# The last five steps of a fused attention-and-experts pipeline as programs of their own, with masked evictions in place of the last head copies

**Trace summary.** How to read it: one execution, slowest core, us unless ns; L and a number is a source line. 1 busy time by engine, 2 the same in 40 slices (tenths; PEclk the granted TensorE clock), 3 DMA queues, 4 the chain that set the end, 5 groups by cost and what they waited for, 6 DMA issues and landing times.

```text
span 856.8 us, 22119 instructions
## 1 busy us (share of the span) xinstructions
PE 730.9 (85%) x7267; PEld 522.7 (61%) x7267; DVE 680.4 (79%) x2999; ACT 587.8 (69%) x1983; POOL 101.8 (12%) x365
## 2 busy tenths in 40 slices
PE   3978767888899999999999999999998777777673
PEld 1556545567767676767676767676766555555431
DVE  5439999989799999999999999999999972433231
ACT  2444879889888888888888888888888578321100
POOL 1000000101102020211111111111111111101000
PEclk9999988989999999999999999999999989988576
DMA  6305210202021212111111212121101010010000
GB/s 252 101 24 186 83 57 2 63 8 69 15 64 18 67 29 55 40 45 48 37 57 27 63 21 66 18 68 16 19 10 20 9 20 18 17 20 7 13 12 11
DMA packets 84269, 37.98 MB, mean 44 GB/s; under 512 B 77673, under 2 KB 80114, under 8 KB 81970
## 3 DMA queue, kind: packets, MB, share of 16 engines
q1 hardware_dynamic: 82704, 35.28, 15.9%
q10 hardware_dynamic: 1442, 1.19, 0.4%
HBM read 25.55 MB, written 4.46 MB: 35 GB/s over the span
## 4 chain that ended last, share of the span: by engine, by line
PE 53%; DVE 23%; ACT 7%; SPq 5%; issue 4%; DMA 2%; POOL 0%; POOLq 0%; DVEq 0%; ACTq 0%
DVE junk_v L1133 11%; PE quad_ps L611 8%; PE expert_ps L807 7%; PE quad_ps L625 7%; PE quad_ps L671 5%; PE z_ps L738 3%; PE z_ps L715 3%; SPq L484 3%; PE o_ps L684 2%; PE quad_ps L648 2%; PE z_ps L759 2%; ACT s_sb L931 2%; PE quad_ps L807 2%; PE z_ps L695 2%; PE z_ps L697 2%
## 5 line engine op out<-in xcount | busy, mean ns | idle before, releaser
L1133 DVE SCALAR_TENSOR_TENSOR junk_v<-s_sb,tau 128x257 bf16<-128x257 f32 x512 | 221.5, 480 | 1.1
L931 ACT ACTIVATE s_sb<-s_sb,neg 128x257 f32<-128x257 f32 x256 | 133.4, 536 | 5.0 <-POOL neg L523 4.7
L923 ACT ACTIVATE junk_a<-s_sb,neg 128x257 bf16<-128x257 f32 x256 | 128.4, 504 | 5.4 <-DVE neg L1167 5.4
L611 PE MATMUL quad_ps<-ctx_sb,wk 128*128 128x257 f32 x448 | 112.7, 396 | 6.8 <-ACT s_sb L894 6.8
L1087 DVE MAX8 top<-s_sb 128x8 f32<-128x257 f32 x256 | 96.2, 412 | 21.2 <-ACT s_sb L894 21.2
L1133 DVE SCALAR_TENSOR_TENSOR junk_v<-s_sb,low 128x257 bf16<-128x257 f32 x256 | 109.6, 482 | 0.6
L807 PE MATMUL expert_ps<-f_w_exp,f_xt 128*128 128x512 f32 x192 | 97.8, 633 | 0.5 <-ACT f_xt L975 0.5
L611 PEld LDWEIGHTS quad_ps<-ctx_sb,wk 128*128 128x128 f32 x448 | 85.5, 201 | 19.4 <-ACT s_sb L894 6.9
L625 PE MATMUL quad_ps<-wv,ctx_sb 128*128 128x256 f32 x352 | 87.7, 392 | 0.6 <-ACT a_t L902 0.6
L902 ACT ACTIVATE a_t<-quad_ps 128x512 f32<-128x512 f32 x128 | 69.6, 602 | 22.4 <-PE quad_ps L671 22.2
L671 PE MATMUL quad_ps<-ident,s_sb 128*128 128x128 f32 x512 | 71.5, 286 | 13.0 <-issue 6.2
(11 more groups left out here) (177 smaller groups left out, 1298.0 us busy)
## 6 DMA issues: line engine op xcount, KB each, us to landing
ctx_sb<-in_ctx_t SPq DMA_DIRECT2D x16, 1028.0 KB, 5.2
x_sb<-in_x SPq DMA_DIRECT2D x4, 512.0 KB, 5.7
queries<-q_t SPq DMA_DIRECT2D x4, 512.0 KB, 3.1
q_bd<-queries SPq DMA_DIRECT2D x128, 16.0 KB, 1.9
f_w_exp<-in_w_exp SPq DMA_DIRECT2D x1, 2048.0 KB
al_wide<-al_t SPq DMA_DIRECT2D x128, 1.0 KB
o_t<-o_sb SPq DMA_DIRECT2D x128, 16.0 KB, 2.6
f_bd<-f_q SPq DMA_DIRECT2D x128, 16.0 KB, 1.9
```

The source lines that it names most:

```text
L611: mm = nc.tensor.matmul(key_bank(g, m)[:, 0:LK], wk[:, c, m * P:(m + 1) * P], ctx_sb[:, g % 2, b, c, :], start=(c == 0), stop=(c == NC - 1))
L923: nc.scalar.activation(junk_a[:, r % JUNK, :], s_sb[:, g % 3, r // T, r % T, 0:LK], ACT.Relu, bias=neg4[:, g % 2, r:r + 1], accum_out=f4[: ...
L931: ins = nc.scalar.activation(row, row, ACT.Relu, bias=neg5[:, g % 2, r:r + 1], accum_out=weight_sum[:, g % 2, r:r + 1])
L1133: newton.post(v.scalar_tensor_tensor(junk_v[:, r % JUNK, :], row, t[:, 0, r:r + 1], row, ALU.is_gt, ALU.mult, accum_out=total[:, 0, r:r + 1]))
```

**Old kernel.**

| | before |
|---|---|
| median of 3 runs | 860.61 us (857.64 to 861.76) |
| the profiled execution | 858.59 us, span 856.8 us |
| TensorE (PE) busy | 730.9 us, 85% of the span |
| VectorE (DVE) busy | 680.4 us, 79% |
| ScalarE (ACT) busy | 587.8 us, 69% |
| GpSimd (POOL) busy | 101.8 us, 12% |

**Computes.**

```python
def layernorm(x): ...                # no affine part, eps 1e-5
# x: (64, 32, 256), ctx: (64, 257, 256), 16 heads of 16 channels, 8 experts, float32
x = x + xattn(layernorm(x), ctx)     # q, k, v projections with biases; scores * 0.25;
                                     # sparsemax over the 257 keys; @ v; @ Wo + bo
x = x + attn(layernorm(x))           # causal self-attention over the 32 rows of a batch, softmax; @ W_proj.T + b_proj
x = x + ffn(layernorm(x))            # probs = softmax(x @ router_w.T + router_b)
                                     # y_all = x @ expert_w[e].T + expert_b[e] for all 8 experts
                                     # out = y_all[argmax(probs)] * max(probs)
return x
```

**Modification.** The pipeline's common step now ends at k = 15. Steps 16 and 17 (`TAIL`) and the three behind them are written out for every engine, with an order of pieces of their own, and the tables of bank uses are numbered in that order. In the last groups the head copies by DMA fall away: from group 13 on for the cross-attention's output (`MASKED_OUT`), from 12 on for the self-attention's output (`MASKED_ATTENDED`), from 14 on for its queries (`MASKED_QUERIES`). There ScalarE's eviction multiplies each part by a mask per partition (half_mask, q_scale, with masked biases), so that the other heads' rows are zero, and the projection takes four matmuls over the masked halves in place of two over the gathered tile. The queries' eviction takes eight activations in place of two. From group 14 on `attend` writes the bank of `o_ps`, which is free by then. The gate-weighted expert biases of a late group are added behind three or four pairs of experts in place of two, the store of such a group waits for them, and the flag is read in between. The masks are made once, in step 1, by six small VectorE instructions.

```diff
-STEPS = range(-1, NG + 5)
+STEPS = range(-1, NG)
+TAIL = range(NG, NG + 2)
+END = NG - 1
 FREE_BANKS = NG - 6
+MASKED_OUT, MASKED_ATTENDED, MASKED_QUERIES, FREE_ATTEND = NG - 3, NG - 4, NG - 2, NG - 2
...
+def uses_of_bank(steady, tail, end):
+
+
+    uses = []
+    for steps, pieces in ((STEPS, steady), (TAIL, tail)):
+        for k in steps:
+            uses += [(name, k - behind) for name, behind in pieces if there(k - behind)]
+    return uses + list(end)
+
+
+ACT_ORDER = uses_of_bank(
+    (("last", 2), ("gates", 5), ("probs", 4), ("attend", 4), ("turn_first", 3), ("qk", 3), ("values", 3), ("turn_second", 4), ("scores", 3)),
+    (("probs", 4), ("turn_first", 3), ("qk", 3), ("attend", 4), ("values", 3), ("last", 2), ("gates", 5), ("scores", 3), ("turn_second", 4)),
+    (("probs", END - 1), ("turn_first", END), ("qk", END), ("values", END), ("scores", END), ("gates", END - 2), ("turn_second", END - 1),
+     ("probs", END), ("gates", END - 1), ("turn_second", END), ("gates", END)))
+DVE_ORDER = uses_of_bank(
+    (("route", 5), ("y", 3), ("bias", 5), ("proj", 4), ("scores", 3)), (("y", 3), ("route", 5), ("proj", 4), ("bias", 5), ("scores", 3)),
+    (("y", END), ("route", END - 2), ("proj", END - 1), ("scores", END), ("bias", END - 2), ("route", END - 1), ("proj", END),
+     ("bias", END - 1), ("route", END), ("bias", END)))
...
+DVE_USES = {use: n for n, use in enumerate(DVE_ORDER)}
+
+
+def bias_after(g):
+
+    return 2 if g < NG - 5 else 3 if g == END else 4
...
+                for k in TAIL:
+                    if k - 3 < MASKED_QUERIES:
+                        spread_queries(k - 3)
+                    spread_last(k - 2)
+                    store(k - 5)
+                for g in (END - 2, END - 1, END):
+                    store(g)
                 sp.wait_ge(stored[0], NG // 2 * 16)
                 sp.wait_ge(stored[1], NG // 2 * 16)
...
                 def project(g):
-                    pe.wait_ge(o_in, (g + 1) * (16 * P // DH))
+                    if g < MASKED_OUT:
+                        pe.wait_ge(o_in, (g + 1) * (16 * P // DH))
+                    else:
+                        pe.wait_ge(o_copied, g * G + G)
                     pe.wait_ge(al_in, (g + 1) * (16 * G * NC))
                     dve_room("y", g)
-                    for c in range(NC):
-                        nc.tensor.matmul(dve_ps[:, 0:D], o_t[:, c, :], wo[:, c, :], start=(c == 0), stop=False)
+                    if g < MASKED_OUT:
+                        for c in range(NC):
+                            nc.tensor.matmul(dve_ps[:, 0:D], o_t[:, c, :], wo[:, c, :], start=(c == 0), stop=False)
+                    else:
+                        for c in range(NC):
+                            for j in range(2):
+                                nc.tensor.matmul(dve_ps[:, 0:D], out_half(c, j), wo[:, c, :], start=(c == 0 and j == 0), stop=False)
                     for c in range(NC):
                         mm = nc.tensor.matmul(dve_ps[:, 0:D], al_wide[:, g % 4, c, :], u_sb[:, c * G + g // 4, :], start=False,
                                               stop=(c == NC - 1))
...
-                    pe.wait_ge(bd2_in, (g + 1) * (16 * P // DH))
-                    if there(g - 1):
-                        act_kept("turn_second", g - 1)
-                    else:
-                        act_kept("values", g)
+                    if g < MASKED_QUERIES:
+                        pe.wait_ge(bd2_in, (g + 1) * (16 * P // DH))
+                    pe.wait_ge(act_bank_emptied, ACT_BEFORE_SCORES[g])
                     dve_room("scores", g)
...
-                    act_room("attend", g)
+                    if g < FREE_ATTEND:
+                        act_room("attend", g)
+                        at_ps, made = act_ps, act_bank_made
+                    else:
+                        pe.wait_ge(o_copied, NG * G)
+                        if g > FREE_ATTEND:
+                            pe.wait_ge(attend_kept, g - FREE_ATTEND)
+                        at_ps, made = o_ps, attend_made
...
-                    mm.then_inc(act_bank_made, 1)
+                    mm.then_inc(made, 1)
...
-                    for c in range(NC):
-                        mm = nc.tensor.matmul(dve_ps[:, 0:D], o2_t[:, c, :], w_proj[:, c, :], start=(c == 0), stop=(c == NC - 1))
+                    if g < MASKED_ATTENDED:
+                        for c in range(NC):
+                            mm = nc.tensor.matmul(dve_ps[:, 0:D], o2_t[:, c, :], w_proj[:, c, :], start=(c == 0), stop=(c == NC - 1))
+                    else:
+                        for c in range(NC):
+                            for j in range(2):
+                                mm = nc.tensor.matmul(dve_ps[:, 0:D], attended_half(c, j), w_proj[:, c, :], start=(c == 0 and j == 0),
+                                                      stop=(c == NC - 1 and j == 1))
                     mm.then_inc(dve_bank_made, 1)
...
-                    if k == NG + 2:
-                        pe.wait_ge(least_made, 1)
-                        pe.wait_ge(o_copied, NG * G)
-                        nc.tensor.transpose(o_ps[0:1, 0:P], least[:, :], ident[:, :]).then_inc(flag_turned, 1)
+                for k in TAIL:
+                    old, first, second, third = k - 2, k - 3, k - 4, k - 5
+                    project(first)
+                    route(third)
+                    experts(third, 0)
+                    turn(old, 1, 0)
+                    turn(old, 1, 1)
+                    turn_probs(second)
+                    output(old, 0)
+                    turn_first(first)
+                    turn(old, 2, 0)
+                    turn(old, 2, 1)
+                    project_queries(first)
+                    output(old, 1)
+                    experts(third, 1)
+                    attend(second)
+                    turn(old, 3, 0)
+                    turn(old, 3, 1)
+                    output(old, 2)
+                    project_values(first)
+                    experts(third, 2)
+                    turn_last(old)
+                    output(old, 3)
+                    project_out(second)
+                    turn_gates(third)
+                    if there(old + 1):
+                        turn(old + 1, 0, 0)
+                        turn(old + 1, 0, 1)
+                    gate_biases(third)
+                    experts(third, 3)
+                    self_scores(first)
+                    turn_second(second)
+                project(END)
+                route(END - 2)
+                experts(END - 2, 0)
+                turn_probs(END - 1)
+                turn_first(END)
+                experts(END - 2, 1)
+                attend(END - 1)
+                project_queries(END)
+                experts(END - 2, 2)
+                project_out(END - 1)
+                project_values(END)
+                experts(END - 2, 3)
+                self_scores(END)
+                turn_gates(END - 2)
+                turn_second(END - 1)
+                gate_biases(END - 2)
+                route(END - 1)
+                experts(END - 1, 0)
+                turn_probs(END)
+                experts(END - 1, 1)
+                attend(END)
+                experts(END - 1, 2)
+                project_out(END)
+                turn_gates(END - 1)
+                gate_biases(END - 1)
+                experts(END - 1, 3)
+                pe.wait_ge(least_made, 1)
+                pe.wait_ge(attend_kept, NG - FREE_ATTEND)
+                nc.tensor.transpose(o_ps[0:1, 0:P], least[:, :], ident[:, :]).then_inc(flag_turned, 1)
+                turn_second(END)
+                route(END)
+                experts(END, 0)
+                experts(END, 1)
+                turn_gates(END)
+                experts(END, 2)
+                gate_biases(END)
+                experts(END, 3)
 
             @block.scalar
             def _(act):
@@ -903,9 +1038,23 @@
...
                 def keep_output(g, b):
                     act.wait_ge(o_made, g * G + b + 1)
-                    if b == 0 and g:
-                        act.wait_ge(o_in, g * (16 * P // DH))
-                    nc.scalar.activation(o_sb[:, b::G, :], o_ps[:, 0:P].rearrange("p (c n) -> p c n", c=NC), ACT.Copy).then_inc(o_copied, 1)
+                    if g < MASKED_OUT:
+                        if b == 0 and g:
+                            act.wait_ge(o_in, g * (16 * P // DH))
+                        nc.scalar.activation(o_sb[:, b::G, :], o_ps[:, 0:P].rearrange("p (c n) -> p c n", c=NC), ACT.Copy
+                                             ).then_inc(o_copied, 1)
+                    else:
+                        if b == 0 and g == MASKED_OUT:
+                            act.wait_ge(masks_made, 1)
+                            act.wait_ge(o_in, g * (16 * P // DH))
+                        elif b == 0:
+                            act.wait_ge(dve_bank_made, DVE_USES["y", g - 1] + 1)
+                        for j in range(2):
```

(220 more changed lines are left out.)

19 lines of the change are left out of this document (13 added, 6 removed).

**Outcome.** New time over old: 0.9749, so faster.

The kernel with the change took 837.44 us (837.05 to 839.71) against 859.18 us (857.64 to 861.76) before: a ratio of 0.9749, 95% interval 0.9716 to 0.9783, or 21.7 us less. The profiled execution has a span of 835.4 us, against 856.8.

What follows compares the result with a forecast made beforehand. The prediction took the run-out's chain of waits through the head copies as the bound: about 45 us of copies removed, less 10 us of added mask work, gives 35 us, so 825 us, range 808 to 842.

Steps and rivals of the forecast that it cites:

- The copies bound the run-out: Run-out from 700 us: head copies' issues and landings are 28.5% of 157 us, about 45 us of chain, nearly all removed.
- The masks' work, 10 us: ScalarE and TensorE in the run-out: masked evictions and doubled projections add at most 15 us, perhaps 10 on the chain.
- With little lost or won in the new order: Reordered pieces of the last steps: little lost or won, so the gain stays 45 - 10 = 35 us.
- second limit: TensorE, 740 to 820 us: 22 us idle, perhaps 15 more around; beyond that only a better clock helps.
- The clock: TensorE's granted clock, 0.57 to 0.83 from 760 us on, holds better with gaps closed, and experts take less.
- The other side: Written-out orders put a waiting piece ahead of the chain's own, clock stays 0.57: about 866 us; slower had chance 0.03.

**Why the prediction was nearly right, and what was mis-sized.**

Two terms first. The run-out is the stretch from VectorE's last combination of experts in the common steps to the kernel's last combination; it took 148.2 us before and 124.4 us with the change. The chain of waits is the profile's chain of work that ended last, in which each piece follows what released it.

**The main cause.** The change took 21.7 us off (837.4 against 859.2 us) because in the last five steps the eight-DMA head copies and the old order of TensorE's pieces went together. Neither does it alone: with the masked evictions in the old order the kernel took 852.4 us, 4.0 us less than before (ratio 0.9953, interval 0.9912 to 0.9994), and with the new orders and all copies put back 877.4 us, 20.5 us more (ratio 1.0239). In the new orders the masks are worth about 42 us (ratio 1.0239 to 0.9749). The four run-outs, by what TensorE did in them (us; "head copies" are its waits for them, "gates" the waits of its turn of the experts' gates, which VectorE makes, and "keys" those for ScalarE's eviction of the keys):

| | run-out | busy | head copies | gates | keys | granted clock |
|---|---|---|---|---|---|---|
| before | 148.2 | 108.5 | 16.1 | 12.1 | 2.5 | 0.82 |
| masks, old order | 144.8 | 111.2 | 2.0 | 12.8 | 7.1 | 0.85 |
| copies, new orders | 165.2 | 118.0 | 33.1 | 0.9 | 0 | 0.73 |
| the change | 124.4 | 104.6 | 0 | 0.9 | 1.1 | 0.90 |

The masks end the waits for copies; the new orders end those for the gates, which stood ahead of each output projection in the old program. That the orders gain by these waits is read from the traces; no run changed that piece alone.

**The copies bound the run-out.** Right in direction, too high in price. The prediction priced the copies by their share of the chain of waits, 45 us; piece by piece they are 51.6 us of it. But TensorE stood still for them for only 16.1 us of the run-out before. In the rest it worked on experts, turns and outputs that stood ahead of the copies' consumers in its program, or waited for the gates, and the chain, which follows the wait that ended last, puts that time down to the copy.

**The masks' work, 10 us.** About right. With six of the eight activations of the queries' eviction and half of the doubled projections left out, the change ran 1.1% faster, 9.5 us; the added pieces of the two other masked evictions are not in this.

**"With little lost or won in the new order": the step that failed.** The prediction took 45 - 10 = 35 us from the copies and the masks, and nothing from the order. Measured, the copies' going in the old order gave 4.0 us net, and the new orders then gave 17.5 us (ratio 0.9953 to 0.9749). One term was far too large and another, put at nothing, was most of the gain; that the sum came out 12 us from the measured time, and inside the stated range, is in part luck. The prediction also counted about 37 us of idle TensorE as a second limit, which was well sized (39.7 us in the run-out), but 35 us would have closed nearly all of it: 19.8 us stayed, nearly all in waits for VectorE and ScalarE. The run-out's gain of 23.8 us is 19.9 us less idle time of TensorE and 3.9 us less busy time.

Part of the work that had run beside the copies also came onto the chain: the experts held 19.2 us of the run-out's chain before, 36.0 with the masks in the old order and 26.9 with the change. With half of the experts of the last five groups left out, the masks' gain grew from 4 to 15 us in the timed runs (12 by the spans), while in the traces of those runs the two savings were 9.2 and 13.7 us, so the size of this part is uncertain.

In two of the five steps the change won nothing against the kernel before: from one output projection to the next steps 16 and 17 took 34.3 and 35.0 us before, 34.8 and 34.5 us after. One reason was tried: the scores waited for a PSUM bank that the gate biases left only behind the fourth pair of experts. With the scores put ahead of that pair, and the biases ahead of its combination, the kernel took 828.5 us, 0.8% or 6.7 us less than the change; the second of the two steps fell to 30.6 us, and what lies behind it by 2.6 us. What holds the first one at 34.7 us was not tried; in its trace ScalarE is on most of the chain from 703 to 725 us.

**The clock.** Right. It was to hold better with the gaps closed, and the mean granted clock of the run-out rose from 0.82 to 0.90; with the copies in the new orders, where TensorE waited 33.1 us for copies, it was 0.73. The same pair of experts (two matmuls, four records) takes 3.4 to 3.7 us where the granted clock was at or near 0.50 (1.2 GHz) and 1.7 to 1.9 us where it was 1.00 (2.4 GHz). The Trainium skill ("TensorE: Matmul & The Clock Gate", section "HAM oscillation — how this bites in real kernels") tells of a kernel whose waits for DMAs kept sending the array back to the slow clock; these three run-outs agree, with 0.73, 0.82 and 0.90 where TensorE was idle for 47.1, 39.7 and 19.8 us.

**The other side.** The prediction's way to a slower kernel, 866 us in place of 825, was a waiting piece put ahead of the chain's own while the clock stays low. Such a piece was there (the scores that wait for the bank), but it cost 6.7 us at most and not 41, and the clock rose.

**What to carry to other kernels.**

Price a transfer that you remove by the time that the next engine stands still for it in its own program, not by its length on the chain of waits: here 16 us against 52. Then ask what that engine waits for next. Here the waits for the gates stayed at 12 to 13 us until the order changed, and the wait behind the eviction that replaced a copy grew from 2.5 to 7.1 us. An order that suits short waits can be worse than the old one while the waits are long (20.5 us here), so the two changes are judged together. The Trainium skill ("Perfetto Trace Analysis", section "Optimization Strategies") likewise has one look at what keeps the matmul engine idle, and here TensorE's idle time accounts for 19.9 of the run-out's 23.8 us. And check a wait against the program before it is priced: 3.3 us that the trace put down to a DMA were a wait for the gates.

**What the runs showed of the hardware.**

A head copy of eight small DMAs (16 KB each) costs 0.58 to 0.63 us of issue for each, now and then 1.0 to 2.0 us for one, and the last lands 1.9 to 3.2 us after; a whole copy took 6.4 to 7.7 us. The masked eviction of the queries takes 0.36 us for each of its eight parts, 2.90 us, against 0.62 us for two plain ones. Taking 18.5 us of TensorE's work out of the run-out before left the timed median as it was (ratio 1.0028), while in its profiled execution the run-out was 9.2 us shorter. Over its ten executions the mean granted clock had a median of 0.931, against 0.951 for the kernel with the whole work; whether that took the saving back, no run here shows.
